# Part of the output projection made within attention, and two weight loads issued at other times

## The edit

Six of the 16 head pairs (`EARLY`) leave the final projection. From the seventh head pair on, their part is made inside attention: 64 tiles of 6 matmuls, six tiles in each of nine head pairs and ten in the last, in the same bank `pq`, with three slots per group instead of two; slots 0 and 1 are copied by ScalarE, slot 2 by VectorE. Each tile goes through one of three staging buffers to a scratch array `d_o`. The final projection has 10 matmuls per tile; VectorE alone empties its banks, adding the partial sums that SyncE loads back from `d_o`, 1 MB per row block.

In the first part, the shared weights are loaded after the 13th normalised tile instead of the 8th, V's second weight block is loaded before the expert gathers instead of behind them, and V's last 32 tiles and the first Q and K chunks stand 11 steps later in the feed-forward's order.

```diff
+EARLY = 6
 def attention_plan():
...
+    def place(chunk, k, pos, s, parts):
+        n = len(chunks)
+        for part in range(parts):
+            slots[k + (s + part) // len(pos), pos[(s + part) % len(pos)]] = (n, part)
+        last = s + parts - 1
+        copies[k + last // len(pos), pos[last % len(pos)]] = n
+        chunks.append(chunk)
+        by_vector.append(pos[last % len(pos)] == 2)
+
+    for h in range(NHC):
+        first, c, s = len(chunks), 0, 0
+        if h < EARLY:
+            for c in range(NCHUNK):
+                place(("Q", h + 1, c), h * per, (0, 2), 5 * c - (h > 0), 4)
+        else:
+            for kind in "QQQOQOQOQOQOQO" if h < NHC - 1 else "OOOOOOOOOO":
+                if kind == "Q":
+                    place(("Q", h + 1, c), h * per, (0, 1, 2), s, 4)
+                    c += 1
+                    s += 5
+                else:
+                    place(("O", early), h * per, (0, 1, 2), s, 2)
+                    early += 1
+                    s += 3 if h < NHC - 1 else 5
+        ranges.append(range(first, len(chunks)))
...
-        put(start["M", 0] - 1 + 2 * n, 4, ("V", 2 * NV0 + n // 4, n % 4))
+        put(start["M", 0] + 10 + 2 * n, 4, ("V", 2 * NV0 + n // 4, n % 4))
...
-        put(start["M", 0] + 264 + n, 4, ("P", n // 4, n % 4))
+        put(start["M", 0] + 275 + n, 4, ("P", n // 4, n % 4))
...
+                ft, tc = early_tile(chunk[1])
+                l = chunk[1] // 16
+                if part == 0:
+                    if chunk[1] == 0:
+                        pe.wait_ge(s_oc, NQT * EARLY)
+                    pe.wait_ge(s_woh[l % 2], 16 * (l // 2 + 1))
+                for hc in range(3 * part, 3 * part + 3):
+                    mm = pe.matmul(chunk_bank(n), t_oF[:, hc * S + tc * 128: hc * S + tc * 128 + 128],
+                                   t_woh[l % 2][:, hc * QT:(hc + 1) * QT],
+                                   start=(hc == 0), stop=True, skip_group_check=(hc != 0))
...
             if k >= 3:
                 out(k - 3)
+            if (k, 1) in slots:
+                piece(*slots[k, 1])
             if 2 <= k < K + 2:
                 carry(k - 2)
-            if (k, 1) in slots:
-                piece(*slots[k, 1])
+            if (k, 2) in slots:
+                piece(*slots[k, 2])
...
-            for hc in range(NHC):
+            for hc in range(EARLY, NHC):
                 mm = pe.matmul(bank[n % 4], t_oF[:, hc * S + tc * 128: hc * S + tc * 128 + 128],
...
-            v.tensor_copy(t_ost[tc % 3][:, ft * QT:(ft + 1) * QT], bank[m % 4]).then_inc(s_oev, 1)
+            if ft == 0:
+                v.wait_ge(s_pol[tc % 3], 16 * (tc // 3 + 1))
...
+            v.tensor_tensor(t_ost[tc % 3][:, ft * QT:(ft + 1) * QT], bank[m % 4], t_pol[tc % 3][:, ft * QT:(ft + 1) * QT],
+                            op=ALU.add).then_inc(s_oev, 1)
...
         load_wv(g, 0)
-        g.wait_ge(s_norm, 8)
+        g.wait_ge(s_norm, 13)
         for i, name in enumerate(("sRgT", "sRuT")):
             g.dma_start(t_srgu[i][:], dr[name]).then_inc(s_shw, 16)
...
+        g.wait_ge(s_vf, NV0)
+        load_wv(g, 1)
         g.wait_ge(s_pos, 1)
...
         mk = lambda a: a[:].rearrange("p (m k) -> p m k", m=NT)
-        g.wait_ge(s_vf, NV0)
-        load_wv(g, 1)
...
+        for i in range(3):
+            sp.wait_ge(s_stg[i], 16 * len(range(i, 64, 3)))
+        sp.wait_ge(s_oc, NHC * NQT)
+        for tc in range(NT):
+            if tc >= 3:
+                sp.wait_ge(s_oev, 4 * (tc - 2))
+            sp.dma_start(t_pol[tc % 3][:], d_o[tc * 128:(tc + 1) * 128, :]).then_inc(s_pol[tc % 3], 16)
```

More of the change, by code:

```diff
@@ L106, in attention_plan @@
     per = len(groups) // NHC
[L107 to L115, removed]
+    chunks = [("Q", 0, c) for c in range(NCHUNK)]
+    by_vector = [c % 2 == 1 for c in range(NCHUNK)]
+    slots, copies, ranges, early = {}, {}, [], 0
+    def place(chunk, k, pos, s, parts):
[22 more added lines that the diff above has]
+        ranges.append(range(first, len(chunks)))
+    return groups, chunks, slots, copies, by_vector, ranges
 GAP = 10
@@ L204, in build_program @@
     d_y = nc.dram_tensor("scr_y", [4 * S + 128, H], F32, kind="Internal").ap()
+    d_o = nc.dram_tensor("scr_o", [S, H], F32, kind="Internal").ap()
     d_v = nc.dram_tensor("scr_v", [S, H], BF16, kind="Internal").ap()
@@ L228, in build_program @@
     s_wo123 = ExitStack()
-    t_wo = [None] + [sb(f"wo{i}", [128, NHC * QT], BF16, s_wo123) for i in range(1, 4)]
+    t_wo = [sb(f"wo{i}", [128, (NHC - EARLY) * QT], BF16, s_wo123) for i in range(4)]
     s_wo123.close()
@@ L319, in build_program @@
     t_oF = sb("oF", [128, NHC * S], BF16, s_at)
-    t_wo[0] = sb("wo0", [128, NHC * QT], BF16, s_at)
+    t_woh = [sb(f"woh{i}", [128, EARLY * QT], BF16, s_at) for i in range(2)]
     s_a2 = ExitStack()
@@ L326, in build_program @@
     t_y = [sb(f"y{i}", [128, 2 * QT], BF16, s_a2) for i in range(2)]
+    t_stg = [sb(f"stg{i}", [128, QT], F32, s_a2) for i in range(3)]
     t_q[0], t_k[0] = sb("q0", [128, S], BF16, s_a2), sb("k0", [128, S], BF16, s_a2)
@@ L329, in build_program @@
     t_ost = [sb(f"ost{i}", [128, H], F32, s_at) for i in range(3)]
+    t_pol = [sb(f"pol{i}", [128, H], F32, s_at) for i in range(3)]
     s_at.close()
@@ L353, in build_program @@
     s_acc = [sem(f"added{i}") for i in range(2)]
+    s_pol = [sem(f"early_out_loaded{i}") for i in range(3)]
+    s_woh = [sem(f"early_wo_loaded{i}") for i in range(2)]
+    s_stg = [sem(f"early_out_stored{i}") for i in range(3)]
     s_ost = [sem(f"out_added{i}") for i in range(3)]
@@ L412, in build_program @@
     s_oev = sem("proj_copied_by_vector")
-    s_oea = sem("proj_copied_by_scalar")
     NCONST = 11 * 16
@@ L417, in build_program @@
     NINIT = 24
-    groups, slots, copies, chunk_by_vector = attention_plan()
+    groups, chunks, slots, copies, chunk_by_vector, chunk_ranges = attention_plan()
+    q_chunk = {c[1:]: n for n, c in enumerate(chunks) if c[0] == "Q"}
+    o_chunk = {c[1]: n for n, c in enumerate(chunks) if c[0] == "O"}
     K = len(groups)
@@ L519, in v_piece, with piece @@
                 mm.then_inc(s_vf, 1)
-        def piece(hp, c, part):
-            n = hp * NCHUNK + c
-            i, nt = divmod(c, 4)
+        def piece(n, part):
+            chunk = chunks[n]
             if part == 0:
@@ L528, in piece @@
                     pe.wait_ge(*chunk_copied(n - 1))
-                if nt == 0:
+            if chunk[0] == "Q":
+                _, hp, c = chunk
+                i, nt = divmod(c, 4)
+                if part == 0 and nt == 0:
                     pe.wait_ge(s_w[i], 16 * (hp + 1))
[L531 to L536, removed]
+                for hc in range(4 * part, 4 * part + 4):
+                    mm = pe.matmul(chunk_bank(n), t_w[i][:, hc * 128:(hc + 1) * 128],
+                                   t_xnF[:, hc * S + nt * QT: hc * S + (nt + 1) * QT],
+                                   start=(hc == 0), stop=True, skip_group_check=(hc != 0))
+                if part == 3:
+                    mm.then_inc(s_pf, 1)
+            else:
+                ft, tc = early_tile(chunk[1])
[7 more added lines that the diff above has]
+                                   t_woh[l % 2][:, hc * QT:(hc + 1) * QT],
+                                   start=(hc == 0), stop=True, skip_group_check=(hc != 0))
+                if part == 1:
+                    mm.then_inc(s_pf, 1)
         pe.wait_ge(s_ident, 16)
@@ L708, in tensor_program @@
             elif item[0] == "P":
-                piece(0, item[1], item[2])
+                piece(item[1], item[2])
         def z(k):
@@ L715, in z @@
             if qt == 0 and g == 1:
-                for n in (NCHUNK * (hp + 1) - 1, NCHUNK * (hp + 1) - 2):
+                for n in last_copies(hp):
                     pe.wait_ge(*chunk_copied(n))
@@ L791, in tensor_program @@
             if n >= 4:
[L792 to L795, removed]
-            for hc in range(NHC):
+                pe.wait_ge(s_oev, n - 3)
+            for hc in range(EARLY, NHC):
                 mm = pe.matmul(bank[n % 4], t_oF[:, hc * S + tc * 128: hc * S + tc * 128 + 128],
-                               t_wo[ft][:, hc * QT:(hc + 1) * QT],
-                               start=(hc == 0), stop=True, skip_group_check=(hc != 0))
+                               t_wo[ft][:, (hc - EARLY) * QT:(hc - EARLY + 1) * QT],
+                               start=(hc == EARLY), stop=True, skip_group_check=(hc != EARLY))
             mm.then_inc(s_of, 1)
@@ L902, in scalar_program @@
                 ln_of(k - 1)
[L904 to L909, removed]
+            if (k, 1) in copies:
+                copy_chunk(act, copies[k, 1])
     def chunk_bank(n):
@@ L923, in chunk_copied, with last_copies, early_tile @@
         return s_pea, sum(not copied_by_vector(i) for i in range(n + 1))
+    def last_copies(hp):
+        ns = [q_chunk[hp, c] for c in range(NCHUNK)]
```

(66 more changed lines are left out.)

## The program it belongs to

```python
# x: (8, 2048, 2048); per core one (2048, 2048) slice
xn = layernorm(x)
q, k, v = (split_heads(xn @ W.T) for W in (Wq, Wk, Wv))      # 32 heads of 64
z   = q @ k.T / 8
lom = where(mask, -softplus(z), 0)                           # mask: strictly lower triangle
s   = reverse_cumsum(lom) - lom
att = where(mask, exp(log_sigmoid(z) + s), 0)
attention = merge_heads(att @ v) @ Wo.T
# feed-forward of the same xn: 32 low-rank experts of width 1408, top 4 per token, and a shared expert
y  = sum over the 4 experts e of a token: w_e * Cd_e(Ud_e(Rd(silu(Cg_e(Ug_e(Rg xn))) * Cu_e(Uu_e(Ru xn)))))
sh = the same with the shared weights (width 2816)
out = x + attention + y + sh
```

## The kernel as it stood

| What | Value |
|---|---|
| Time before, median | 2589.73 us |
| The profiled execution's own time | 2593.44 us |
| Its span, slowest core (core 7) | 2591.9 us |
| Busy: TensorE, VectorE, ScalarE, GpSimd | 2056.7, 1645.8, 1631.9, 486.0 us |
| Normalisation | from 0 to about 160 us |
| Feed-forward | to about 1100 us |
| Attention | to about 2355 us |
| Output projection | the rest |

### One profiled run, no edit

How to read it: one execution, slowest core, us unless ns; L and a number is a source line. 1 busy time by engine, 2 the same in 40 slices (tenths; PEclk the granted TensorE clock), 3 DMA queues, 4 the chain that set the end, 5 groups by cost and what they waited for, 6 DMA issues and landing times.

```text
span 2591.9 us, 42760 instructions; the slowest of 8 cores (2524.1 to 2591.9 us)
## 1 busy us (share of the span) xinstructions
PE 2056.7 (79%) x12324; PEld 918.4 (35%) x12324; DVE 1645.8 (63%) x2946; ACT 1631.9 (63%) x1916; POOL 486.0 (19%) x536
## 2 busy tenths in 40 slices
PE   3797967777577776798588888888888888868997
PEld 2443324444344444332132223233223233213443
DVE  4543534455354443499599999899989899993100
ACT  3533424565355544598599888899888899893000
POOL 1004512444344443210011011011011000000000
PEclk8899998999899988899799999999999999989999
DMA  8836486787978778569776776766667761042544
GB/s 204 229 93 128 152 197 190 172 197 188 196 182 182 177 184 204 133 98 122 96 102 91 110 112 93 105 102 95 106 101 105 104 106 17 9 98 33 80 69 79
DMA packets 129406, 326.74 MB, mean 126 GB/s; under 512 B 64087, under 2 KB 84855, under 8 KB 103439
## 3 DMA queue, kind: packets, MB, share of 16 engines
q0 software_dynamic: 65568, 260.87, 56.4%
q1 hardware_dynamic: 63616, 63.12, 8.1%
HBM read 452.47 MB, written 237.14 MB: 266 GB/s over the span
## 4 chain that ended last, share of the span: by engine, by line
PE 44%; issue 15%; DVE 14%; ACT 12%; DMA 11%; SPq 2%; another core or an unknown queue 1%; DVEq 1%; POOL 0%; ACTq 0%; POOLq 0%
PE zp L797 9%; PE pq L532 8%; ACT e L876 5%; PE pL L515 5%; DMA we<-WeT,widx 4%; PE zp L723 3%; PE po L764 3%; DMA wv<-WvT 3%; DMA yst<-x 2%; PE pL L748 2%; PE pL L735 2%; PE pL L650 2%; ACT sp L883 2%; ACT y L890 2%; PE pq L703 1%
## 5 line engine op out<-in xcount | busy, mean ns | idle before, releaser
L876 ACT ACTIVATE e<-zp 128x2048 bf16<-128x2048 f32 (+1 forms) x320 | 546.2, 1707 | 43.1 <-PE po L764 31.5
L1116 DVE TENSOR_TENSOR gu<-g,zp 128x512 bf16<-128x512 bf16 x376 | 244.7, 652 | 420.5 <-ACT g L850 300.9
L1198 DVE TENSOR_TENSOR e<-e,y 128x2048 bf16<-128x2048 bf16 (+1 forms) x320 | 355.9, 1112 | 54.5 <-ACT y L890 54.2
L883 ACT ACTIVATE sp<-sp 128x1024 bf16<-128x1024 bf16 (+1 forms) x320 | 312.8, 977 | 40.5 <-DVE sp L1189 38.9
L850 ACT ACTIVATE g<-zp 128x512 bf16<-128x512 f32 x376 | 213.2, 569 | 174.1 <-PE zp L623 88.3
L890 ACT ACTIVATE y<-pL 128x1024 bf16<-128x1024 f32 (+1 forms) x320 | 301.4, 942 | 16.2 <-PE pL L735 16.0
L515 PE MATMUL pL<-wv,xnF 128*128 128x512 bf16 x896 | 237.4, 394 | 62.3 <-DMA wv<-WvT 44.6
L723 PE MATMUL zp<-q,k 64*128 64x512 bf16 (+1 forms) x1280 | 184.4, 365 | 94.1 <-ACT e L876 73.4
L532 PE MATMUL pq<-xnF,wq 128*128 128x512 bf16 x960 | 249.6, 383 | 10.3 <-DMA wq<-WqT 8.9
L532 PE MATMUL pq<-xnF,wk 128*128 128x512 bf16 x960 | 246.5, 379 | 0.0
L764 PE MATMUL po<-e,vtok 128*64 128x512 bf16 (+1 forms) x1280 | 189.8, 374 | 47.8 <-DMA vtok<-scr_v 24.7
(11 more groups left out here) (188 smaller groups left out, 3134.0 us busy)
## 6 DMA issues: line engine op xcount, KB each, us to landing
out<-scr_y POOLq DMA_DIRECT2D x64, 1024.0 KB, 16.4
yst<-x SPq DMA_DIRECT2D x16, 1024.0 KB, 9.9
out<-yst SPq DMA_DIRECT2D x16, 1024.0 KB
out<-x POOLq DMA_DIRECT2D x16, 1024.0 KB, 28.2
out<-ost POOLq DMA_DIRECT2D x16, 1024.0 KB, 8.7
wv<-WvT POOLq DMA_DIRECT2D x4, 2048.0 KB
scr_v<-vst SPq DMA_DIRECT2D x64, 128.0 KB
wq<-WqT POOLq DMA_DIRECT2D x16, 512.0 KB
```

Source lines behind the costliest of these rows:

```text
L876: act.activation(t_e[k % 4][:].rearrange("p (x q) -> p x q", x=4)[:, :, c0:], zp.ap().rearrange("p (x q) -> p x q", x=4)[:, :, c0:], AF.Ex ...
L883: act.activation(sp, sp, AF.Ln, bias=1.0).then_inc(s_n, 1)
L1116: v.tensor_tensor(t_gu[k % 4][:, 0:W], t_g[k % 4][:, 0:W], bank[U_BANK[k % 2]][:, 0:W], op=ALU.mult).then_inc(s_gu, 1)
L1198: v.tensor_tensor(e, e, y, op=ALU.mult).then_inc(s_att, 1)
```

## A guess before measuring

The prediction took TensorE to be busy throughout the output projection and no engine to be full in attention; 2590 - 68 + 27 - 20 = 2529 us, with a little more from the last pair 2527, range 2485 to 2568.

## Measured

| | before | after |
|---|---|---|
| Median of ten runs | 2576.61 us | 2603.43 us |
| Lowest of ten runs | 2559.58 us | 2539.41 us |
| The profiled execution's own time | 2593.44 us | 2612.25 us |

The account below looks back on a forecast made before the run.

Parts of the forecast that it names:

- The final projection: Last stage: 384 matmuls fewer, worth 83 us, of which 68 us come back as the DMA engines fill up.
- Nine head pairs: Attention: 36 matmuls add 7.8 us to TensorE, staying below 77; five ScalarE copies cost 3 us a pair, 27 us.
- The way to the other side: Attention: every added matmul lengthens the loop; nine pairs cost 7.8 + 3 us each, 97 us; time about 2600 us.
- The last head pair: End of attention, about 90 us with its drain: the added pieces keep the clock up and cost ten copies, about 0.
- The first part: Before attention: V's second weight load hidden 20 us, row loads left alone 8, later projection chunks about -8; together 20 us.

## Looking back

### Why the prediction was right in its direction and half its size

The main cause of the outcome: 72 us came back in the final projection and 23 in front of and at the start of attention, but the head pairs took 57 us of them again, most of it because the chunks of Q and K had been moved into three slots per group (a head pair runs through 20 groups, each with up to three places for such work). With those chunks alone at their new places and no early tile at all (none of the projection's tiles made inside attention), a head pair took 82.7 to 85.7 us; with the same chunks in two slots it took 77.3 to 77.7, as before the change. About 4 us of this difference are the new places', the rest a lower granted clock, which the changed kernel's pairs did not have.

- **The final projection, forecast to give back 68 us of 83 because the DMA engines would fill up: right.** It gave 72 on cores 0 to 3. The DMA share rose from 0.48 to 0.95, and an addition of 1 MB to the output lands in 19 us instead of 8.7. With the partial sums not loaded the stage took 154 us instead of 165.
- **Nine head pairs, forecast at 3 us each for five more copies on ScalarE: the step that failed.** They cost 5.7 us each in the mean, 52 in all, not 27. The price came from busy times: an engine with room left was taken to stay harmless, and the copies were taken as the whole cost. With a third of the added matmuls a pair took 82.6 us at full clock instead of 83.1; with all the matmuls and without the copies of the early tiles 81.3 to 81.8. So the copies are worth 1.6 us, 24 of the 36 matmuls 0.5, and about 4 us come from where the Q and K chunks stand. Before, a group held at most two quarters of a chunk, 8 matmuls; now six of the 20 hold three, 12 matmuls or 2.6 us. TensorE works in order, and ScalarE waits both for a filled chunk, at the copy's fixed place in its own order, and for the matmuls that stand behind the chunk: at full clock, without the copies of early tiles, 5.4 and 2.4 us of such waits in a pair with three slots, 4.1 and 0.9 us with two. ScalarE also copies five of a pair's eight Q and K chunks now instead of four. That copy takes 0.6 us and waits 0.5 to 1.7 of these; how the 4 us divide between it and the fuller groups no run shows.
- **The way to the other side, every added matmul lengthening the loop by its own time: did not happen.** TensorE took 8 us more per pair, and the pair grew by 5.6, which is there without most of these matmuls too.
- **The last head pair, forecast at about 0 because its pieces would keep the clock up: missed by 5 us.** The granted clock did rise, on core 2 from 0.81 to 0.97 over the last 72 us of attention. But from the pair's first output copy to the final projection 66 us passed in the mean of cores 0 to 3, where it had been 61.
- **The first part, forecast to give 20 us: about right, in part by luck.** The first attention matmul came 15.6 us earlier in the mean of cores 0 to 3, though by 27 on one core and 4 later on another. The waits for V's weights (33 us on core 1) did go, and the last router matmul came 14 us earlier; but 28 us of new waits for the shared expert's row buffers took much of that. Another 8 us came from the second head pair's Q weights, for which TensorE no longer waits. The forecast had neither of these two. With the first part alone the kernel took 2580.5 us in one execution against 2584 to 2621, so its share of the total stays open.

On cores 0 to 3 the sum is thus 72 - 52 - 5 + 23, about 39 us with the roundings; the ten runs say 33 for the slowest core. The misses offset each other in part, which is luck: the projection and the first part gave 7 us more than forecast, while the head pairs took 30 us more.

### What to carry to other kernels

Work moved into a pipelined loop is priced by the place it gets, not by the busy time the engines have left: count what each single iteration holds on the in-order engine, and keep that even. When making room for new work, look first at what the old work has to give up for it; here the old chunks' new places cost about 4 us a pair and the new tiles' copies 1.6. To find this, take the new work out and leave the new places, then put the places back too. The reverse, the new tiles beside the chunks at their old places, was not run.

### What the runs showed of the hardware that was not expected

- In attention with the chunks packed into three slots and no early tiles, TensorE's granted clock was 0.94 to 0.98 of full speed in the mean of a pair, so it stood at the lower of its two levels (1.2 and 2.4 GHz) for a small part of it; the same number of matmuls per pair in two slots had 1.00. TensorE's longest idle stretch in a pair was 2.0 us in the one and 1.4 in the other. With the 36 added matmuls of the early tiles and without their copies it was back at 1.00, and the pairs were shorter with this added work, 81.3 to 81.8 us, than without it, 82.7 to 85.7.
- An accumulating DMA of 1 MB that lands in 8.0 to 8.8 us by itself took 19 to 22 us (medians of the runs with loads) with a plain load of 1 MB per row block beside it, while the stage as a whole grew by only 10 us: several were in flight at once, as 16 times 19 us is more than the stage's 165.
